# Step addresses of the edge stages packed into one number per group of four steps

## The edit

One word per group holds the block number of its first step (6 bits), the increments to the next three (2 bits each) and, for the sums of the attention stage, a bit for the bank of each step. `make_words` builds it on DVE at a stage's start. TensorE, ScalarE and DVE load one word of a group (`Plan.fetch`) and take addresses, bank and copy target out of it by shifts, masks, sums and a product in registers. In the message stage DVE loads its word at a group's first step and not in the group before. The transfers of the 16-bit addresses are gone. `plan_sums`, which replaces `work_out_spots` after group 0, is left out of the diff below.

```diff
@@ -1807,23 +1807,64 @@
                         project(n, p2[:, n % 2, 0:DIM], sT, 1, proj2)
 
 
-class Starts:
-
-
-    def __init__(self, eng, tag, off, top, most=G):
-        self.eng, self.off, self.top = eng, off, top
-        self.regs = [eng.alloc_register(name=f"{tag}_start{j}") for j in range(most)]
-
-    def fetch(self, at, n):
-
-        self.eng.load(self.regs[0:n], self.off[0:1, bass.ds(at, n)])
-
-    def values(self, first, n, top=None):
-        return [self.eng.snap(r, min_val=0, max_val=self.top if top is None else top) for r in self.regs[first:first + n]]
-
-    def load(self, at, n):
-        self.fetch(at, n)
-        return self.values(0, n)
+class Plan:
+
+
+
+
+
+    BITS = 18
+
+    def __init__(self, eng, tag, words, stride, keep):
+        self.eng, self.words, self.stride = eng, words, stride
+        self.regs = [eng.alloc_register(name=f"{tag}_word{n}") for n in range(keep)]
+        self.word = {}
+
+    def fetch(self, t):
+
+        reg = self.regs[t.n % len(self.regs)]
+        self.eng.load([reg], self.words[0:1, t.n:t.n + 1])
+        self.word[t.n % len(self.regs)] = self.eng.snap(reg, min_val=0, max_val=(1 << Plan.BITS) - 1)
+
+    def start(self, t, p):
+
+        word = self.word[t.n % len(self.regs)]
+        block = word & 63
+        if p:
+            block = block + ((word >> (4 + 2 * p)) & 3)
+        return block.with_bounds(min_val=0, max_val=NB - 1) * self.stride
+
+    def other(self, t, p):
+
+        return (self.word[t.n % len(self.regs)] >> (4 + p)) & BANK
+
+    def bank(self, t, p):
+        return (BANK - self.other(t, p)).with_bounds(min_val=0, max_val=BANK)
+
+    def start_before(self, t):
+
+        word = self.word[t.n % len(self.regs)]
+        return ((word & 63) + (word >> 17)).with_bounds(min_val=0, max_val=NB - 1) * self.stride
+
+
+BANK = 512
+
+
+def make_words(dve, V, ln, words, blk, work):
+
+
+
+    steps = blk.rearrange("o (g j) -> o g j", j=SG)
+    first, total, more = steps[:, :, 0], work[0], work[1]
+    for j in range(1, SG):
+        ln.mark(V.tensor_tensor(more[j - 1], steps[:, :, j], first, ALU.subtract))
+    ln.wait()
+    ln.mark(V.scalar_tensor_tensor(total, more[0], 64.0, first, ALU.mult, ALU.add))
+    ln.wait()
+    ln.mark(V.scalar_tensor_tensor(total, more[1], 256.0, total, ALU.mult, ALU.add))
+    ln.wait()
+    ln.mark(V.scalar_tensor_tensor(words, more[2], 1024.0, total, ALU.mult, ALU.add))
...
@@ -2036,42 +2076,33 @@
             @block.tensor
             def _(pe):
                 TE = nc.tensor
-                pe.wait_ge(c_in, 32)
+                pe.wait_ge(planned, 1)
                 pe.wait_ge(made, 8)
-                starts = Starts(pe, "at_pe", off, (NB - 1) * AW, 2)
-                spots = Starts(pe, "at_pe_spot", pe_spots, (NB - 1) * AW, 2 * SG)
-                others = Starts(pe, "at_pe_other", act_spots, OUT_TOP, SG)
+                plan = Plan(pe, "at_pe", words, AW, 2)
+                sum_plan = Plan(pe, "at_pe_sum", sum_words, AW, 2)
 
                 def go_on(t, p):
 
 
 
-                    if not t.exists():
-                        return
                     w, j = step_of(t, p)
-                    if p == 0:
-                        if t.n == 0:
-                            pe.wait_ge(spotted, 1)
-                        spots.fetch(t.n * 2 * SG, 2 * SG)
-                        others.fetch(t.n * 2 * SG, SG)
                     if j == 0:
                         pe.wait_ge(rescaled, w + 1)
-                        bank, old = spots.values(p, 1, OUT_TOP)[0], spots.values(SG + p, 1)[0]
-                        TE.matmul(out[:, bass.ds(bank, AW)], m.ident[:, :], m.acc_l0[:, bass.ds(old, AW)], start=True, stop=False)
-                        return
-                    begin, close = (out[:, CLEAR:][:, bass.ds(at, 2)] for at in (spots.values(SG + p, 1, OUT_TOP)[0], others.values(p, 1)[0]))
+                        TE.matmul(out[:, bass.ds(sum_plan.bank(t, p), AW)], m.ident[:, :], m.acc_l0[:, bass.ds(sum_plan.start(t, p), AW)],
+                                  start=True, stop=False)
+                        return
                     pe.wait_ge(kept, w * STEPS + j - 1)
-                    TE.matmul(begin, zeros[:, :], zeros[:, 0:2], start=True, stop=False)
-                    TE.matmul(close, zeros[:, :], zeros[:, 0:2], start=False, stop=True).then_inc(opened, 1)
+                    TE.matmul(out[:, CLEAR:][:, bass.ds(sum_plan.other(t, p - 1), 2)], zeros[:, :], zeros[:, 0:2], start=True, stop=False)
+                    TE.matmul(out[:, CLEAR:][:, bass.ds(sum_plan.other(t, p), 2)], zeros[:, :], zeros[:, 0:2], start=False, stop=True).then_inc(opened, 1)
 
                 def near(t, p):
 
 
                     if not t.exists():
                         return
-                    if p % 2 == 0:
-                        starts.fetch(t.n * SG + p, 2)
-                    at = starts.values(p % 2, 1)[0]
+                    if p == 0:
+                        plan.fetch(t)
+                    at = plan.start(t, p)
                     if p == 0:
                         pe.wait_ge(hotT_in, t.n + 1)
                     before = t.plus(-1)
@@ -2088,12 +2119,15 @@
                     if not t.exists():
                         return
                     if p == 0:
+                        if t.n == 0:
+                            pe.wait_ge(spotted, 1)
+                        sum_plan.fetch(t)
                         pe.wait_ge(hot_in, t.n + 1)
                         pe.wait_ge(z_in, t.n + 1)
                     if p % 2 == 0:
                         pe.wait_ge(weighed, 2 * t.n + p // 2 + 1)
                     go_on(t, p)
-                    at = spots.values(p, 1, OUT_TOP)[0]
+                    at = sum_plan.bank(t, p)
                     ends = step_of(t, p)[1] == STEPS - 1
                     for k in range(SPAN):
                         j = SPAN * p + k
@@ -2150,7 +2184,7 @@
                 A = nc.scalar
                 one = m.ones[:, 0:1]
 
-                spots = Starts(act, "at_act_spot", act_spots, OUT_TOP, 2 * SG)
+                plan = Plan(act, "at_act", keep_words, AW, 2)
 
                 def keep_block(t, p):
 
@@ -2162,17 +2196,18 @@
                     if p == 0:
                         if t.n == 0:
                             act.wait_ge(spotted, 1)
-                        spots.fetch(t.n * 2 * SG, 2 * SG)
+                        plan.fetch(t)
                     if j == 0:
                         if w == 0:
                             return
                         act.wait_ge(out_in, w * STEPS)
+                        source, to = plan.bank(t, -1), plan.start_before(t)
                     else:
                         act.wait_ge(opened, w * (STEPS - 1) + j)
+                        source, to = plan.other(t, p), plan.start(t, p)
                     if w or j > 1:
                         act.wait_ge(kept, w * STEPS + j - 1)
-                    A.copy(m.acc_l0[:, bass.ds(spots.values(SG + p, 1, (NB - 1) * AW)[0], AW)],
-                           out[:, bass.ds(spots.values(p, 1)[0], AW)]).then_inc(kept, 1)
+                    A.copy(m.acc_l0[:, bass.ds(to, AW)], out[:, bass.ds(source, AW)]).then_inc(kept, 1)
 
                 def far_columns(t):
...
@@ -2254,42 +2289,48 @@
                 V.memset(carry[:, :], -BIG).then_inc(made, 1)
                 V.memset(m.area[:, 0:DIM], 0.0).then_inc(made, 1)
                 V.memset(m.area.rearrange("p (b a) -> p b a", a=AW)[:, :, DIM:AW], 0.0).then_inc(made, 1)
+                dve.wait_ge(c_in, 16)
+                ln = Links(dve, word)
+                spare_row = top[0:1, 0:AGROUPS], [runs[0:1, 0, 0:AGROUPS], runs[0:1, 1, 0:AGROUPS], shifted[0:1, 0:AGROUPS]]
+                make_words(dve, V, ln, words[:, :], blk[0:1, 1:1 + SUPER], spare_row)
+                dve.sem_inc(planned, 1)
+                first_steps = lambda at: blk[:, at:at + SUPER].rearrange("p (w j) -> p w j", j=STEPS)[:, :, 0]
+                V.tensor_tensor(keep, first_steps(1), first_steps(0), ALU.is_equal).then_inc(made, 1)
                 V.memset(zeros[:, :], 0.0).then_inc(made, 1)
                 V.memset(out, 0.0).then_inc(made, 1)
-                dve.wait_ge(c_in, 32)
-                first_steps = lambda at: blk[:, at:at + SUPER].rearrange("p (w j) -> p w j", j=STEPS)[:, :, 0]
-                V.tensor_tensor(keep, first_steps(1), first_steps(0), ALU.is_equal).then_inc(made, 1)
                 dve.wait_ge(made, 9)
-                starts = Starts(dve, "at_dve", off, (NB - 1) * AW, 1)
+                plan = Plan(dve, "at_dve", words, AW, 1)
                 HEAD0, TAIL0 = 0, WSTEPS + 2
 
-                def work_out_spots():
-
-
-
-                    ln = Links(dve, spot)
...
@@ -2309,11 +2350,11 @@
 
 
 
-                    starts.fetch(t.n * SG, 1)
+                    plan.fetch(t)
                     dve.wait_ge(fac_in, t.window + 1)
                     if t.window:
```

(93 more changed lines are left out.)

## The computation

```python
h = relu(layernorm(x)); q, k, v = h @ Wq + bq, h @ Wk + bk, h @ Wv + bv      # 8 heads of 32
scores = einsum('ehd,ehd->eh', q[src], k[dst]) / sqrt(32)
e = exp(scores - segment_max(scores, dst)[dst])
x = x + segment_sum(v[src] * (e / segment_sum(e, dst)[dst])[:, :, None], dst)

h = relu(layernorm(x)); t = logmap0(h)
att = sigmoid(silu(concat([t[src], t[dst], w]) @ att_w1 + att_b1) @ att_w2 + att_b2) * w
agg = segment_sum(logmap(h[src], h[dst]) * att, src) / 100
x = x + expmap(proj_tan(logmap(h, h) + mlp(agg), h), h)
```

## Where the time went without the edit

| | before |
|---|---|
| median of three runs | 3853.68 us (3849.68 to 3854.47) |
| the profiled execution | 3852.76 us, its span 3851.0 us |
| TensorE busy | 2983.5 us (77%) |
| DVE busy | 3240.3 us (84%) |
| ScalarE busy | 2338.1 us (61%) |
| GpSimd busy | 1965.4 us (51%) |
| instructions | 58,889 |
| granted clock of TensorE, mean | 0.907 |

### One profiled run, no edit

How to read it: one execution, slowest core, us unless ns; L and a number is a source line. 1 busy time by engine, 2 the same in 40 slices (tenths; PEclk the granted TensorE clock), 3 DMA queues, 4 the chain that set the end, 5 groups by cost and what they waited for, 6 DMA issues and landing times. The chain is left out here.

```text
span 3851.0 us, 58889 instructions
## 1 busy us (share of the span) xinstructions
PE 2983.5 (77%) x13542; PEld 2430.8 (63%) x13542; DVE 3240.3 (84%) x8696; ACT 2338.1 (61%) x6401; POOL 1965.4 (51%) x2404
## 2 busy tenths in 40 slices
PE   3536444577777777777773879999999999999875
PEld 2434333466666666666652758888888888888664
DVE  8999999677777777777775669999999999999877
ACT  3225543366666666666654757777777777777567
POOL 1000000676666667776640067777777777777300
PEclk9867767799999999999986989999999999999988
DMA  2121001877777777777744576766666666666361
GB/s 57 43 57 41 20 21 38 257 234 223 224 224 224 221 226 221 223 224 219 224 150 107 165 197 199 196 189 193 185 191 192 189 191 189 187 191 189 93 136 54
DMA packets 295243, 635.83 MB, mean 165 GB/s; under 512 B 78196, under 2 KB 147122, under 8 KB 294656
## 3 DMA queue, kind: packets, MB, share of 16 engines
q0 software_dynamic: 141312, 463.96, 42.1%
q1 hardware_dynamic: 153602, 168.11, 15.4%
HBM read 587.26 MB, written 44.65 MB: 164 GB/s over the span
## 5 line engine op out<-in xcount | busy, mean ns | idle before, releaser
L2567 POOL DMA_INDIRECT area<-d_xr,col x880 | 885.9, 1007 | 536.2 <-DMA col<-by_src_edge_cols 243.1
L2660 PE MATMUL ms_near_a<-low,ms_hotT 128*128 x1760 | 534.0, 385 | 65.3 <-issue 40.7
L2031 POOL DMA_INDIRECT low<-d_qv,col x440 | 448.7, 1020 | 202.4 <-issue 128.9
L2100 PE MATMUL at_out<-at_pv,at_hot 128*128 128x264 f32 x1760 | 548.8, 439 | 0.0
L2661 PE MATMUL ms_near_c<-tab_c,ms_hotT 128*128 x1760 | 524.0, 379 | 0.0
L2081 PE MATMUL at_kx<-area,tab_c 128*128 x1760 | 501.5, 413 | 20.2 <-DVE tab_c L2261 14.4
L2174 ACT COPY area<-at_out x439 | 165.6, 377 | 425.6 <-PE at_out L2065 387.2
L2081 PEld LDWEIGHTS at_kx<-area,tab_c 128*128 128x128 f32 x1760 | 365.1, 208 | 87.9 <-issue 22.3
L2660 PEld LDWEIGHTS ms_near_a<-low,ms_hotT 128*128 128x128 f32 x1760 | 323.8, 189 | 141.2 <-issue 98.7
L2680 PE MATMUL ms_out<-ms_more,ms_hot 128*128 128x257 f32 x1408 | 363.6, 382 | 4.1 <-DVE low L2815 4.1
L2661 PEld LDWEIGHTS ms_near_c<-tab_c,ms_hotT 128*128 128x128 f32 x1760 | 333.8, 190 | 48.6
(11 more groups left out here) (397 smaller groups left out, 6696.6 us busy)
## 6 DMA issues: line engine op xcount, KB each, us to landing
tab_c<-by_dst_marks SPq DMA_DIRECT2D x110, 512.0 KB, 5.7
ms_near_no<-by_src_near SPq DMA_DIRECT2D x110, 224.0 KB
area<-d_xr,col POOLq DMA_INDIRECT x880, 3.7
d_qv<-low SPq DMA_DIRECT2D x10, 1120.0 KB, 5.0
low<-d_qv,col POOLq DMA_INDIRECT x448, 4.0
d_xr<-mid_hm SPq DMA_DIRECT2D x5, 1128.8 KB, 7.3
first_x<-in_x_dram SPq DMA_DIRECT2D x5, 1120.0 KB
tab_c<-in_x_dram SPq DMA_DIRECT2D x5, 1120.0 KB, 7.5
```

Source lines behind the costliest of these rows:

```text
L2031: pool.indirect_dma_start(out=ring[t.n % SLOTS][:, k, :], out_offset=None, in_=m.d_qv, in_offset=bass.IndirectOffsetOnAxis(ap=col[:, t.h, ...
L2100: last = TE.matmul(out[:, bass.ds(at, AW)], hot[:, t.h % 2, j, :], pv[:, t.h % 2, j].rearrange("p h d -> p (h d)"), start=False, stop=(end ...
L2567: pool.indirect_dma_start(out=far_rows(t, p)[:, k, :], out_offset=None, in_=m.d_xr, in_offset=bass.IndirectOffsetOnAxis(ap=col[:, t.h, SPA ...
L2660: TE.matmul(near_a[:, (SPAN * p + k) % 4, 0:TW], rows, m.tab_a[:, bass.ds(at, TW)], start=True, stop=True)
```

## A guess before measuring

TensorE's register loads were taken to bound the attention stage; 3854 less 145 us there (165 less some 20 for DVE's waits) and 10 in the message stage gave about 3700 us, range 3615 to 3800, 0.88 for faster.

## Measured

The edit saved 2.8% of the run time.

| | before | after |
|---|---|---|
| median | 3853.26 us (3849.68 to 3855.07, 8 runs) | 3746.25 us (3740.82 to 3752.57, 8 runs) |
| ratio | | 0.9724, 95% interval 0.9713 to 0.9735 |
| span of the profiled execution | 3851.0 us | 3754.0 us |
| first to last product of the attention's sums | 743.1 to 2055.1 us, 1312.0 | 746.1 to 1943.9 us, 1197.8 |
| first to last near product of the messages | 2238.9 to 3618.6 us, 1379.7 | 2125.1 to 3520.0 us, 1394.9 |

The change saves 107 us. In the two traces, whose spans differ by 97 us, the attention's sums take 114 us less and the messages' near products 15 us more; what lies before, between and behind them differs by +3, -3 and +2 us. The profiled execution of the kernel after took 3755.75 us, some 9 us more than the median.

What follows compares the result with a forecast made beforehand.

Steps and rivals of the forecast that it cites:

- TensorE's register loads bound the attention stage: Attention stage, TensorE: 9.5 us busy plus 2.45 us idle at its twelve register loads make the whole 12.0 us per group.
- One word in place of twelve registers: TensorE's attention loads: 0.17 us per register, 0.4 us per load, 0.7 us for one word; 1.6 to 1.9 us per group can go.
- The next limit, GpSimd at 0.95 + 0.30 us per gather, 10.0 us per group, room for 220 us: Attention stage: once TensorE's loads go, GpSimd's gathers bound at 10.0 us per group, allowing at most 220 us gain.
- At a window's first step 1.2 us become free before DVE's rescale takes over: Attention stage, TensorE: only about 1.2 us free there, so the mean gain is about 1.5 us, 165 us for 110 groups.
- DVE's waits for the window's transposition take back some 20 us: Attention stage: DVE's waits for the window's transposition and weights take back some 20 us more of the gain.
- Some 10 us less in the message stage: Message stage: TensorE and DVE are nearly always busy, so only small gaps before L2660 can go, some 10 us.
- The gap of 0.75 us: Message stage, TensorE before L2660: idle time of 0.75 us, read as left by a load of two registers.
- The rival, register arithmetic that isn't hidden: TensorE: some 50 more register operations at 0.06 us, 3 us per group; time about 3920 us; 0.08 for slower.

## Looking back

### Why the prediction was right in its direction and too large in its size

The prediction forecast 3700 us, some 155 us less than before; the kernel takes 3746.3 us, 107 us less. Both stages gave less than forecast: the attention stage 114 us in place of 145, the message stage 15 us of loss in place of 10 us of gain.

**TensorE's register loads bound the attention stage: right.** TensorE was 9.5 us busy and some 2.45 us idle per group of 12.0 us, at the place of its loads. With them gone the group takes 10.9 us and the stage 114 us less. A seventh of GpSimd's gathers left out changes nothing in the kernel before (3851.9 us) and saves 71 us after the change (3674.8 us).

**One word in place of twelve registers: the wrong property.** The prediction took 0.17 us for each register and 0.4 us for the load, whatever was in it. The main cause of the measured gain is that TensorE no longer loads 16-bit numbers: twelve registers of 16-bit numbers took 2.91 us, twelve of 32-bit numbers 0.93 us, the one packed word 0.30 us. With twelve 32-bit registers loaded again in every group the changed kernel still takes 3750.4 us; with the same twelve read as 16-bit numbers it takes 3999.5 us. The packing's own share is not shown: twelve registers of 32 bits more cost 4 us, within the spread of the runs, but with GpSimd as the limit a small cost on TensorE would not be seen, and unpacked addresses in 32 bits were not tried.

**The next limit, GpSimd at 0.95 + 0.30 us per gather, 10.0 us per group, room for 220 us: the term that was mis-sized.** 0.95 us is the median of a gather, but some take up to 2.0 us; the mean is 1.02 us on the page of before and 1.06 us on that of after. 8 x (1.06 + 0.30) is 10.9 us, which is the measured period, and leaves room for about 120 us, of which 114 came. The mean of before would have given 10.6 us and room for 158 us, so a part was not to be read there. The mean gather grew with how close the gathers came: 0.99 us at 0.59 gathers per us (the kernel before with seven of eight, 323 in 550 us), 1.05 at 0.67 (the kernel before, 367 in 550), 1.06 at 0.73 (after, 329 in 450). Why they lengthen is not shown.

**At a window's first step 1.2 us become free before DVE's rescale takes over: half right.** A window is two groups, and at its first step TensorE waits until DVE has rescaled the block. This wait did take over, and ends the wait in each of 41 cases, but nothing became free: the gap was 2.6 us and is 2.9 us now. In one window of each trace TensorE starts 0.72 us behind the rescale where it started 1.30 us behind, and the rescale ends 2.1 us behind TensorE's last product where it was 1.3 us; in the mean from 900 to 1800 us it is 0.73 and not 1.28 us, and 2.17 and not 1.34 us. Before, DVE waited for ScalarE's copy each time; now it comes to the rescale from other work. So what the loads gave up there, DVE took. With GpSimd as the limit some of this wait costs nothing, but not all: with seven of eight gathers it is still 2.5 us. The idle time that went is all at the other group of a window, where a gap of 2.3 us is gone. The prediction's mean is also off by a little: 1.2 and 1.6 us have a mean of 1.4 us, 154 us for 110 groups, and not 1.5 and 165.

**DVE's waits for the window's transposition take back some 20 us: not seen.** The waits for the transposition are 3.3 us per window in both kernels (121.0 us in 37 windows before, 133.9 us in 41 after), and those for ScalarE's weights, 63.2 us in 38 windows before, no longer appear.

**Some 10 us less in the message stage: missed, it is 15 us more.** Its near products run over 1394.9 us where they ran over 1379.7. With TensorE's part of that stage alone put back they take 1381.8 us and the kernel 3737.8 us. The gap of 0.75 us that the prediction read as the load's stays nearly as it was (36.8 us in place of 40.7 over the whole stage), so a load of 0.30 us in place of 0.52 did not close it. TensorE's idle time within the stage is the same 45 us, and its busy time rose from 1335 to 1350 us. What in the new address code does this on an engine that is 97% busy stays open.

**The rival, register arithmetic that isn't hidden:** in the attention stage it did not decide the time, as GpSimd sets it. One register operation takes 0.03 to 0.08 us in the trace, near the 0.06 us assumed, but there are fewer: TensorE runs about 35 of them per group in place of 23, 12 more and not 50. In the message stage it may be what costs the 13 us.

### What to carry to other kernels

Ask for the loads into registers by their line before repacking anything. If they are of 16-bit numbers, first try the table in 32 bits, which took eight registers from 1.92 to 0.60 us, and pack only if a load still shows as idle time. When a gap on the limiting engine goes, size the next limit by the mean of its rows, tail included, and not by the duration seen most often; and leave room for that mean to grow when the work comes closer together. Where a gap is about to be closed, look at what the engine ahead in the chain will be doing then: here DVE came to its rescale later and took what was freed. On an engine that is 97% busy, measure the address code for each stage alone: here the same edit saved 114 us in one and cost 15 us in the other.

### What the runs showed of the hardware

A load of registers from SBUF cost by element where the elements had 16 bits, 0.21 to 0.29 us each on TensorE, ScalarE and DVE, and far less where they had 32: one 0.30 us, four 0.339 us, eight 0.595 us on TensorE.

Idle stretches on TensorE were at times followed by a lower clock. In the kernel with the 16-bit loads put back TensorE stands idle for 3.2 us up to 1404.69 us. The granted clock in this gap, behind it, and a few us later:

```profile
core 0: us, PE busy (x) PEld busy (x) DVE busy (x) ACT busy (x) POOL busy (x), PEclk, DMA share, GB/s
1402.00:1405.00 3.00, 0.31 (x1) 0.30 (x2) 1.63 (x2) 2.02 (x3) 2.37 (x3) 1.00 0.83 257
1406.00:1408.00 2.00, 2.00 (x6) 1.51 (x6) 0.00 (x0) 0.00 (x0) 1.39 (x3) 0.50 0.72 221
1410.00:1417.00 7.00, 5.21 (x28) 3.82 (x26) 6.93 (x11) 4.09 (x12) 2.01 (x3) 1.00 0.62 189
```

and from its timeline the products behind the gap and a few us later:

```profile
1404.69 0.82 PE L2096 MATMUL at_out<-area,ident 128*128 x2 [3.21 <-issue]
1405.30 1.97 PE L2142 MATMUL at_out<-at_pv,at_hot 128*128 128x264 f32 x4
...
1408.83 1.14 PE L2142 MATMUL at_out<-at_pv,at_hot 128*128 128x264 f32 x4
```

The same four products take 1.97 us behind the gap, most of it at the lower of the two levels (0.50, 1.2 GHz), and 1.14 us at the higher (1.00, 2.4 GHz). So the 2.9 us loads cost more than their own length wherever a drop follows. The Trainium skill has it so (TensorE: Matmul & The Clock Gate, The HAM clock gate): the throttled state is the default and activity releases it; this trace agrees, with 0.50 behind the gap and 1.00 once the products had run on. Not every gap did it, and its length alone does not decide. In the kernel before, at two gaps that follow one another:

```profile
1401.61 0.17 PE L2064 MATMUL at_out<-at_zeros 128*128 128x2 bf16 x1 [2.33 <-issue]
...
1401.86 1.78 PE L2100 MATMUL at_out<-at_pv,at_hot 128*128 128x264 f32 x4
...
1414.35 0.71 PE L2060 MATMUL at_out<-area,ident 128*128 x2 [2.60 <-issue]
1414.89 1.05 PE L2100 MATMUL at_out<-at_pv,at_hot 128*128 128x264 f32 x4
```

The four products took 1.78 us behind the shorter gap and 1.05 us behind the longer one.
